# A band block moved from ScalarE to SyncE, v's first half behind k, bias and normalise reordered, and layer weights split into smaller loads

**Profile.** One profiled execution on the slowest core, in us unless ns is written; L12 is line 12 of the kernel. 1 busy time (PEld: TensorE's weight loads), 2 busy tenths in 40 slices (PEclk: granted clock), 3 DMA queues, 4 the chain that ended last, 5 costly groups with the idle time before them and its releaser, 6 DMA issues. The chain is left out here.

```text
span 573.4 us, 15706 instructions; the slowest of 8 cores (568.3 to 573.4 us)
## 1 busy us (share of the span) xinstructions
PE 505.3 (88%) x6250; PEld 354.6 (62%) x6250; DVE 428.4 (75%) x669; ACT 414.1 (72%) x781; POOL 371.6 (65%) x263
## 2 busy tenths in 40 slices
PE   4687799999999999999999999999997597888875
PEld 3433467677677767677777776777766475445443
DVE  3656788898888888888889888889886415577843
ACT  3244568898888898888889888889887445466663
POOL 3048888878777878777877877787774105266440
PEclk9889899999999999999999999999999889555678
DMA  5920001421124211251022510131111105000000
GB/s 115 312 83 2 22 18 23 114 66 29 25 66 141 62 29 39 63 150 51 21 71 63 143 41 23 51 78 25 30 25 30 26 12 143 3 1 2 2 0 10
DMA packets 31611, 31.63 MB, mean 55 GB/s; under 512 B 15793, under 2 KB 24498, under 8 KB 30770
## 3 DMA queue, kind: packets, MB, share of 16 engines
q1 hardware_dynamic: 31538, 30.62, 20.2%
HBM read 20.64 MB, written 0.13 MB: 36 GB/s over the span
## 5 line engine op out<-in xcount | busy, mean ns | idle before, releaser
L1040 POOL TENSOR_TENSOR wa_qks<-wa_qkn,wa_tab_s 128x512 f32<-128x512 f32 x96 | 148.1, 1562 | 51.2 <-DVE wa_qkn L898 51.0
L1046 POOL TENSOR_TENSOR wa_qkc<-wa_qkc,wa_qks 128x1024 f32<-128x1024 f32 x48 | 112.9, 2352 | 33.6 <-DVE wa_qkc L907 29.7
L892 DVE TENSOR_REDUCE wa_ssq<-wa_sq 128x16 f32<-128x1024 f32 x48 | 58.5, 1220 | 46.6 <-ACT wa_sq L780 46.6
L907 DVE TENSOR_TENSOR wa_qkc<-wa_qkn,wa_tab_c 128x1024 f32<-128x1024 f32 x48 | 61.5, 1282 | 1.5
L665 PE MATMUL wa_ps_vo<-st_band,wa_v_sb 128*64 128x128 f32 x768 | 53.9, 283 | 8.8 <-ACT wa_v_sb L788 8.2
L1050 POOL TENSOR_TENSOR wa_prob<-wa_prob,wa_srec 128x1024 f32<-128x1024 f32 x24 | 45.7, 1903 | 13.8 <-DVE wa_srec L927 13.8
L683 PEld LDWEIGHTS wa_ps_t<-wa_o_sb,st_o 128*128 128x128 f32 x384 | 46.4, 192 | 12.9 <-issue 10.0
L665 PEld LDWEIGHTS wa_ps_vo<-st_band,wa_v_sb 128*64 128x64 f32 x768 | 42.9, 139 | 17.3 <-issue 17.0
L608 PE MATMUL wa_ps_q<-st_qkv,XS 128*128 128x512 f32 x96 | 50.1, 647 | 3.9 <-ACT wa_qT L797 2.2
L619 PE MATMUL wa_ps_vo<-st_qkv,XS 128*128 128x512 f32 x96 | 52.3, 627 | 0.5 <-ACT wa_v_sb L788 0.5
L608 PE MATMUL wa_ps_k<-st_qkv,XS 128*128 128x512 f32 x96 | 47.5, 617 | 3.2 <-ACT st_kT L797 1.4
(11 more groups left out here) (213 smaller groups left out, 1122.7 us busy)
## 6 DMA issues: line engine op xcount, KB each, us to landing
st_qkv<-in_w_qkv SPq DMA_DIRECT2D x6, 1024.0 KB, 6.2
st_band<-wa_probT SPq DMA_DIRECT2D x96, 64.0 KB
st_qkv<-in_w_qkv SPq DMA_DIRECT2D x6, 512.0 KB, 4.6
st_o<-in_w_o SPq DMA_DIRECT2D x6, 512.0 KB, 4.5
st_up<-in_w_up SPq DMA_DIRECT2D x6, 384.0 KB, 6.3
wa_v_prev<-wa_v_sb SPq DMA_DIRECT2D x72, 32.0 KB, 1.9
st_down<-in_w_down SPq DMA_DIRECT2D x6, 192.0 KB, 6.4
st_diag<-wa_probT SPq DMA_DIRECT2D x72, 16.0 KB, 2.3
```

The costliest lines, as they stand in the source:

```text
L892: dve.tensor_reduce(ssq[:, x, :], sq[:, x], AX.X, ALU.add).then_inc(ssq_done, 1)
L907: dve.tensor_tensor(qkc[:, x], qkn[:, x], table, ALU.mult).then_inc(cosined, 1)
L1040: last = pool.tensor_tensor(qks[:, x, :, to], qkn[:, x, :, src], table, ALU.mult)
L1046: pool.tensor_tensor(qkc[:, x], qkc[:, x], qks[:, x], ALU.add).then_inc(rotated, 1)
```

**Timings so far.**

| | before |
|---|---|
| time, median of 3 runs | 575.12 us (573.35 to 575.38) |
| time of the profiled execution | 575.28 us |
| its span, slowest core (core 6) | 573.4 us (cores 568.3 to 573.4) |
| PE, PEld busy | 505.3 us (88%), 354.6 us (62%) |
| DVE busy | 428.4 us (75%) |
| ACT busy | 414.1 us (72%) |
| POOL busy | 371.6 us (65%) |
| DMA, queue q1 | 30.62 MB, 20.2% of 16 engines |

**Reference program.**

```python
def attn_layer(x, Wqkv, qs, ksc, Wo):
    q, k, v = split_heads(x @ Wqkv)
    q = l2norm(q) * qs
    k = l2norm(k) * ksc
    q = q * cos * scale + rotate_half(q) * sin * scale
    k = k * cos / scale + rotate_half(k) * sin / scale
    # each window of 32 queries sees its own window of keys and the one before
    sim = einsum(q_windows, k_windows_own_and_previous) * 8
    attn = softmax(where(mask, -max, sim))
    return (attn @ v_windows_own_and_previous) @ Wo

def ffn_layer(x, g, bln, W1, b1, W2, b2):
    xn = (x - mean) / sqrt(var + 1e-5) * g + bln
    a, gate = split(xn @ W1 + b1)
    return a * gelu(gate) @ W2 + b2

for i in range(6):
    x = attn_layer(shift_tokens(x), Wqkv[i], ...) + x
    x = ffn_layer(shift_tokens(x), ...) + x
```

**Change tried.** Five edits in one. COPIED goes from 3 to 2, so that ScalarE copies the own blocks of windows 0 and 1 and SyncE moves those of windows 2 and 3 (before: window 3 alone). On TensorE, project_v(m, 0) moves from ahead of turn(m-1, 1) to behind project_qk(m, 1); on ScalarE, its v_copy moves behind squares(m, 1). On VectorE, normalise(m, 1) moves ahead of maxima(m-1), with gate_bias and up_bias now both behind the maxima. The load of q's and k's weights, one transfer of 1024 KB, becomes two of 512 KB in two periods, v's follows in the third (before: the second); the feed-forward weights are loaded in two periods (before: one), with the small vector first.

```diff
-    def load_qk(self, sp, layer):
-        par = layer % 2
-        sp.dma_start(self.qkv[:, par, 0:2 * INNER], self.w["w_qkv"][layer][:, 0:2 * INNER]).then_inc(self.qk_w[layer % 2], 16)
-
-    def load_v(self, sp, layer):
-        par = layer % 2
-        sp.dma_start(self.qkv[:, par, 2 * INNER:], self.w["w_qkv"][layer][:, 2 * INNER:]).then_inc(self.v_w[layer % 2], 16)
+    def load_qkv(self, sp, layer, x):
+
+        par, cols = layer % 2, slice(INNER * x, INNER * x + INNER)
+        done = self.v_w if x == 2 else self.qk_w
+        sp.dma_start(self.qkv[:, par, cols], self.w["w_qkv"][layer][:, cols]).then_inc(done[layer % 2], 16)
...
-    def load_ff(self, sp, layer):
+    def load_up(self, sp, layer):
         par = layer % 2
+        sp.dma_start(self.vec[:, par], self.w["ffn_vec"][layer]).then_inc(self.ff_w[layer % 2], 16)
         sp.dma_start(self.up[:, par], self.w["w_up"][layer]).then_inc(self.ff_w[layer % 2], 16)
-        sp.dma_start(self.down[:, par], self.w["w_down"][layer]).then_inc(self.ff_w[layer % 2], 16)
-        sp.dma_start(self.vec[:, par], self.w["ffn_vec"][layer]).then_inc(self.ff_w[layer % 2], 16)
+
+    def load_down(self, sp, layer):
+        sp.dma_start(self.down[:, layer % 2], self.w["w_down"][layer]).then_inc(self.ff_w[layer % 2], 16)
...
-        COPIED = 3
+        COPIED = 2
         MOVED = 16 * (2 * (P // W) - 1 - COPIED)
...
-                        st.load_qk(sp, layer)
-                    if step == 1:
-                        st.load_v(sp, layer)
+                    if step < 3:
+                        st.load_qkv(sp, layer, step)
                     if step == 3:
                         sp.wait_ge(x_done, before)
                         st.load_o(sp, layer)
                     if step == 4:
-                        st.load_ff(sp, layer)
+                        st.load_up(sp, layer)
+                    if step == 5:
+                        st.load_down(sp, layer)
...
-                        pe.wait_ge(st.qk_w[lay(n) % 2], 16 * (lay(n) // 2 + 1))
+                        pe.wait_ge(st.qk_w[lay(n) % 2], 32 * (lay(n) // 2 + 1))
...
-                    if head:
-                        project_v(m, 0)
                     if scores:
                         turn(m - 1, 1)
                     if tail:
                         centred(m - 3)
                     if head:
                         project_qk(m, 1)
+                        project_v(m, 0)
...
                     if head:
                         squares(m, 0)
                         norms(m, 0)
-                        v_copy(m, 0)
...
                     if head:
                         squares(m, 1)
+                        v_copy(m, 0)
                     if tail:
                         rstds(m - 3)
-                    if live(m - 2):
-                        own_bands(m - 2, (2,))
                     if head:
                         norms(m, 1)
...
                     if tail:
                         scale_centred(m - 3)
+                    if head:
+                        normalise(m, 1)
                     if live(m - 1):
                         maxima(m - 1)
                     if tail and (m - 3) % TILES == 0:
                         gate_bias(m - 3)
-                    if head:
-                        normalise(m, 1)
-                    if tail and (m - 3) % TILES == 0:
                         up_bias(m - 3)
                     if tail:
                         hidden(m - 3)
```

More of the change, by code:

```diff
@@ L431, in load_first @@
         self.load_gain(sp, 0)
-        self.load_qk(sp, 0)
-        self.load_v(sp, 0)
+        for x in range(3):
+            self.load_qkv(sp, 0, x)
         for dst, key in ((self.centre, "centre"), (self.mean_ones, "mean_ones"), (self.ident16, "ident16")):
@@ L437, in load_first @@
         self.load_o(sp, 0)
-        self.load_ff(sp, 0)
+        self.load_up(sp, 0)
+        self.load_down(sp, 0)
         self.load_gain(sp, 1)
-        self.load_qk(sp, 1)
-        self.load_v(sp, 1)
+        for x in range(3):
+            self.load_qkv(sp, 1, x)
         self.load_o(sp, 1)
-        self.load_ff(sp, 1)
+        self.load_up(sp, 1)
+        self.load_down(sp, 1)
 def windowed_attention_stack(nc, sems, st, ident, XS, YT):
```

**Predicted.** TensorE, busy 65.90 of 68.00 us over four slots, left at most some 12 us to gain. Gains of 1.8 to 4.5 us less 3 us lost were summed to 0 to 1 us gained: 574.5 us, between 569.5 and 579.

**Outcome.** New time over old: 1.0149, so slower.

The changed kernel took 583.8 and 584.1 us in its two undisturbed runs (two more were disturbed, which is why the median of all four stands at 587.0 us), against 574.24 us before, the median of four: ratio 1.0149, 95% interval 1.0092 to 1.0206. It is slower by 1.5%; 574.5 us had been forecast, with 579 us as the upper end.

The account below looks back on a forecast made before the run.

Parts of the forecast that it names:

- strongest way to the other side: SyncE's extra band transfer pushes the diag transfers 0.6 us back; values wait 0.3 us in three of four slots: about 579.
- the values' wait for the v copy: TensorE's values wait 0.33 us for the second v copy, which could start earlier without ScalarE's third own block.
- The gate's bias: In six slots with biases it comes about 1.1 us later; gelu waits, ScalarE's work behind slips 0.5 us: 3 us lost.
- The steady slots: Stack slots without ScalarE's third own block: 0.1 to 0.25 us gained each, over 18 slots 1.8 to 4.5 us.
- The weight loads: The larger number of smaller weight loads should cost nothing, as the transfers sit between the bands.
- The sum itself: Gains of 1.8 to 4.5 us against 3 us lost in slots with biases, given as 0 to 1 us gained.

**Why the prediction was wrong.**

574.5 us had been forecast, a gain of 0 to 1 us in sum; the changed kernel took 583.8 and 584.1 us, 1.0149 times the kernel before.

**The main cause is the ninth SyncE transfer of a slot.** The change moves one own block from ScalarE to SyncE, so nine transfers instead of eight are issued one behind the other, 0.61 us each, and the four diag transfers, for which the values matmuls wait, are the last of them. With that ninth transfer left out of the changed kernel (its block copied by nobody), the ratio to the kernel before fell from 1.0149 (1.0092 to 1.0206) to 0.9987 (0.9957 to 1.0018). In the old order the move alone measured 1.0082 (1.0051 to 1.0113), and without the transfer 0.9964 (0.9938 to 0.9990). The mean wait of the values for diag data was 9.4 us a core with it and 5.1 us without in the new order, 7.0 and 2.8 us in the old. And the slot that has no diag work is equally long with and without the transfer: 16.63 us in the new order, 16.65 us in the old. That speaks for the place ahead of the diag transfers as the cost, and not the move's bytes or SyncE's time as such; a transfer added at that place with nothing else changed was not measured.

**The step that failed first: the ninth transfer was left out of the sum.** The forecast had it as its strongest way to the other side, 0.3 us in three of four slots, about 579 us, and put 0 in the sum. The mechanism and the size per slot were close: over the cores the waits rose by 6.5 us in the mean, 0.36 us in each of the 18 slots with diag work. The trace of the kernel before gives no reason for the 0. Its rows on core 6, the first band transfers and the two values matmuls of a slot:

```profile
286.59 1.83 SPq L551 DMA_DIRECT2D st_band<-wa_probT  x3
...
293.46 1.09 PE L665 MATMUL wa_ps_vo<-st_band,wa_v_sb 128*64 128x128 f32 x16 [0.33 <-ACT wa_v_sb L788]
...
294.36 0.42 PE L674 MATMUL wa_ps_vo<-st_diag,wa_v_prev 128*64 128x128 f32 x4
```

The four diag transfers of this slot were issued over 2.59 us from 289.10, so the last one began near 291.1; with the median landing of 2.3 us it was there at 293.4, and the matmul that needs it began at 294.36. That is 1.0 us of slack, and the ninth transfer takes 0.63 of it. What is left, 0.4 us, is less than the scatter of one issue (0.61 us at the median, up to 1.9 on that core in that trace) or landing (1.8 to 3.3). A median says whether the data is usually there; the wait is paid in the slots where it is not. On the changed kernel's slowest core it was paid in 15 slots of 18, 0.83 us each, up to 2.1.

**The slack shrank from the other side too.** The forecast counted the values' wait for the v copy, 0.33 us, as part of the gain. That wait went, and the values now ask for the diag data earlier: their first matmul starts 6.5 us after q's normalise in the changed kernel, 6.9 us before (mean of slots 4 to 22 over the cores). With the block given up by ScalarE in the old order it is 6.8 us. This fits the 2.3 to 2.4 us more of diag waits that the new order has with ScalarE relieved, with the ninth transfer (9.4 against 7.0) and without it (5.1 against 2.8). Whether it is also the whole difference between the ratios 1.0149 and 1.0082 is not shown; their intervals overlap.

The Trainium skill, DMA: Bandwidth & Descriptors, section "Anatomy of one DMA — SWDGE (gpsimd) path", gives a transfer issued by GpSimd a nearly constant cost of about 2.0 us, most of it waiting for the write to be confirmed. The 16 KB diag transfers here are issued by SyncE instead, and landed in 1.8 us at the least and 2.3 us at the median, which is close to it; the scatter up to 3.6 us on the changed kernel's slowest core is this trace's.

**The slowest core sets the time, and the wait differs by core.** From slot 0 to slot 23 the stack took only 4.2 us more in the mean of the cores (386.7 to 390.9), but the diag waits ran from 6.4 to 12.5 us over the cores, and the spans from 565.2 to 582.0. The slowest core had 10.5 us more of these waits than the same core before, beside 8.6 us more of span. The forecast summed one core's slots as if all were alike. In the two runs of 583.8 and 584.1 us the spans of the 8 cores had a mean of 575.6 us and the slowest a mean of 582.2; in 13 runs of the kernel before, of 573.1 to 578.3 us, these were 570.4 and 573.9. So some 5 us are the mean core's and 3 us the wider spread's. Which core is the slowest changes: in the second of the two runs it was core 1, and not core 6.

**The gate's bias: right in mechanism, wrong for the changed kernel.** The forecast was 0.5 us lost in each of six slots with biases, since the gelu must wait for a bias made about 1.1 us later. With the new order alone and ScalarE's third block still there, the bias came 1.3 us later and those slots grew by 0.40 us (17.22 to 17.62). In the changed kernel the bias came 0.65 us later and the gelu 0.14 us, and with the ninth transfer left out such a slot measured 17.07 us, less than the 17.22 before: without the third block (0.63 us of ScalarE ahead of k's norms) normalise waits 0.21 us for the norms instead of 0.83, and maxima and bias come sooner with it. Two edits had been priced one by one that act on the same chain.

**The steady slots: right in size where no diag wait covers it.** A gain of 0.1 to 0.25 us a slot had been forecast. It was there without diag work, 16.63 against 16.77 us, and in the other slots without biases when the ninth transfer is left out, 16.89 against 17.01; in the changed kernel these others took 17.24. Without diag work it comes from relieving ScalarE (16.65 us in the old order too). The other slots took 16.99 us with ScalarE relieved in the old order, but single slots with a diag wait blur these means.

**A term that was missing: the first slots.** Slots 1 to 3 of the stack, where little work of other slots fills the engines, took 50.56 us before, 51.72 in the changed kernel, 52.55 with the new order alone, and 52.29 in the changed kernel without its ninth transfer. The forecast multiplied a steady slot and did not look at them. Part of this loss goes with TensorE's clock. On core 6 the two windows of these slots, before and changed (the last columns are the granted clock, DMA share and GB/s):

```profile
50.28:100.00 49.72, 43.02 (x611) 28.26 (x611) 40.31 (x45) 33.60 (x66) 42.32 (x28) 0.97 0.08 19
```

```profile
48.68:100.51 51.83, 45.53 (x610) 29.69 (x613) 39.98 (x45) 32.67 (x64) 40.33 (x28) 0.93 0.09 21
```

TensorE was granted its lower level (1.2 GHz) once in these slots before and twice in the changed kernel. The additional time came early, where v's first half no longer fills the gap ahead of the rotated k; TensorE's rows there, before and changed:

```profile
50.32 1.07 PE L628 MATMUL wa_ps_k<-ident,wa_qkc 128*128 128x128 f32 x8 [1.69 <-POOL wa_qkc L1046]
51.64 1.99 PE L608 MATMUL wa_ps_k<-st_qkv,XS 128*128 128x512 f32 x4 [0.25 <-ACT st_kT L797]
```

```profile
48.74 1.41 PE L631 MATMUL wa_ps_k<-ident,wa_qkc 128*128 128x128 f32 x8 [2.56 <-POOL wa_qkc L1045]
50.05 3.30 PE L611 MATMUL wa_ps_k<-st_qkv,XS 128*128 128x512 f32 x4
```

It stood idle for 2.56 us instead of 1.69, and the four matmuls behind took 3.30 us at the lower level against 1.99 at 2.4 GHz. In the kernel before the five cores with a mean clock of 0.97 to 1.00 in these slots took 49.7 to 50.1 us, the three at 0.93 took 51.7. No run set the clock apart from the order. Together with the steady gain the first slots make the new order worth nothing: 385.9 us for the whole stretch with it and 385.7 without, ScalarE relieved and the ninth transfer left out in both.

**The weight loads: no cost shows.** The new order with the smaller loads measured 1.0085 (1.0050 to 1.0120), with the old loads 1.0110 (1.0067 to 1.0153), ScalarE copying three blocks in both. Beside the ninth transfer the loads were not tried alone.

**The sum itself** had a slip: 1.8 to 4.5 us gained and 3 us lost make between 1.2 us lost and 1.5 us gained, not 0 to 1 gained, and 0.3 us in 18 slots added to 574.5 us are 579.9, not 579. Neither matters beside the term left out.

What stays open: why single issues and landings of the same transfer scatter as they do, how much of the first slots' loss is the clock's, and whether diag data issued ahead of the own blocks would only move the wait to the band; that was not tried.

**What to carry to other kernels.**

Before a transfer is added to a queue, count what is issued behind it: take the last one's issue, add the landing, and compare the slack with the scatter (largest, not median) of both. Work moved off a busy engine gives nothing back if the queue that takes it feeds the next wait, and what it does give back lets the consumer ask earlier, which uses up slack as well. Edits that touch one chain of waits are priced together, and the filling slots of a pipeline are looked at apart from the steady ones, with the granted clock beside them.

**What had not been expected of the hardware.**

The tile view of diag on the slowest core of the changed kernel (the issue's min/median/max in ns, what the matmuls waited for, the landing):

```profile
L560 SPq DMA_DIRECT2D st_diag<-wa_probT x72: 595/613/1935, 86.6 to 469.9; - x72
...
  DMA st_diag<-wa_probT: 12.5, 15
...
DMA to landing us min/median/max: 1.8/2.3/3.6
```

The issue of one and the same kind of 16 KB transfer on SyncE took 0.60 us at the least, 0.61 at the median and 1.94 us at the most, and the landing 1.8 to 3.6 us, with DMA engines busy only a fifth of the span. On the kernel before this core had nearly the same scatter (issue up to 1.91 us, landing 1.8 to 3.3), where it cost one wait.

The long issues are not spread evenly. Of the band and diag issues in the 18 slots with diag work, over all cores, 151 of 1296 took more than 1 us in the changed kernel, 111 of 1152 before, about one per slot and core. Counted from slot 0, the values of slot 22 waited for diag data on all 8 cores in every kernel measured here; in the kernel before this slot alone made 2.1 of the 2.9 us.

Cores running the same program differed by 16.8 us in their spans (565.2 to 582.0) in the profiled execution and by 13.2 in the other run of 584.1 us. In the kernel before they differed by 5.1 us in the profiled execution and by 2.5 to 10.6 in 27 other runs of up to 579.9 us; the changed kernel less its ninth transfer reached 13.4. Only part of the spread is the diag waits', which differ by 6.1 us over the cores.
